# Score products moved between the value products of a step's two key tiles

## Chip, cores and metric

One core of one Trainium2 chip. The metric is the device time of one execution in microseconds (us), the median of several runs. The profile is that of one further execution, taken by the hardware profiler.

## What is computed

A perceiver block on x (2 x 512 x 512) with a context ctx (2 x 8192 x 512): cross attention, then a linear attention on x itself, then a mixture of eight experts, each on a normalised x and added to it. The loop that matters here is the cross attention, with 16 query heads of 32 columns and one key and one value of 32 columns for all heads:

```python
qh  = (layernorm(x) @ w_q).reshape(B, L, 16, 32).transpose(0, 2, 1, 3)
kvp = concatenate([ctx, ctx], 1) @ w_kv
k, v = kvp[..., :32], kvp[..., 32:]
prob = softmax(einsum('bhid,bjd->bhij', qh, k) / sqrt(32))
out  = einsum('bhij,bjd->bhid', prob, v).reshape(B, L, 512) @ w_concat
```

(Memory and input are the same context, so that each key counts twice in both sums of the softmax, and the kernel walks over the 8192 keys once.)

## The kernel before

The program is written by hand for each engine, with semaphores between them; each engine runs its own instructions in the order in which they are written.

**Steps and rounds.** A step is one head of one batch with 256 keys, as two key tiles of 128, against all 512 queries. With 2 batches, 16 heads and 32 steps to a head there are 1024 steps (`ALL_STEPS`), in 128 rounds of 8 (`NP`). Step 0 of each round belongs to one of the last two heads of a batch, which are done in full precision ("whole"); steps 1 to 7 belong to the other 14 heads. `step_at(g)` (L276) gives batch, head, step of the head and number of the head for step g.

**The chain of one step.**
- `scores(g)` (L1378, products at L1386) makes two products of 512 columns, keys against queries, into one of two pairs of PSUM banks (`2 * (g % 2)`). So it waits for the exponential of step g - 2, which read that pair (`exp_done`).
- ScalarE's `exponentials(g)` (L553, L558) waits for the scores and for a free place in `prob` (8 places, one to a step of the round; the values of step g - 8 free it), and writes the exponentials of both tiles in 32 bits.
- VectorE (L967 to L974) takes the upper 16 bits away from these and leaves the low parts in `prob_lo`. Four operations in a round: step 1 alone, then steps 2 and 3, 4 and 5, 6 and 7 together. Each waits for the exponential of its last step. Step 0 needs none.
- `values(g)` (L1418, L1433) multiplies with the values: for each key tile `a` eight products of 65 columns, four blocks of queries by high and low part. At steps 1, 2, 4 and 6 it first waits for the low parts (`lo_ready`, L1426); at the first step of a head it waits for a free output slot and clears it with one product (`clear`, L1392).
- `values_whole(g)` (L1395, L1405) is the same for step 0 of a round, in 32 bits: one product of 512 columns for each tile, that is recorded as two; it waits for `exp_done` of its own step (L1401). At two places of a batch's heads `fold_whole` (L1410, L1414) follows.
- At the end of a head ScalarE copies the sums out between two exponentials (L561 to L576).

**The order on TensorE** is written out in the loop at L1440. Five scores (`LEAD`) go ahead; then each step g issues `scores(g + 5)` and behind it `values(g)`, or `values_whole(g)` for step 0. So the scores of round r + 1, step 3, stand directly ahead of the values of round r, step 6. Where the prediction speaks of the scores of step 3 ahead of step 6, those are meant.

SP issues the DMAs. In the loop none depends on TensorE's order except the loads behind L372, which wait for the last values of the loop.

Of the kernel before, what the change touches and what calls it, by code (L numbers as in the profile page):

```python
# [24 lines left out]
def perceiver_block(nc, x, ctx_in, w_q, w_kv, w_concat, w_qkv, b_qkv, w_proj, b_proj, gate_w, w_u, w_v, w_o, out):  # L25
    B, L, D = x.shape
    M = ctx_in.shape[1]
    H = D // DH
    E, _, R = w_u.shape
    DC = D // P  # L30
    LT = L // P
# [10 lines left out]
    LEAD = 5  # L42
# [10 lines left out]
    with ExitStack() as stack:  # L53
# [112 lines left out]
        def kept(b, blk, i):  # L166

            k = b * KT + blk * (KT // 2) + 4 * i
            if FIRST_KEPT <= k < KT:
                return v_rest[:, k - FIRST_KEPT:k - FIRST_KEPT + 4]  # L170
            k -= 0 if k < FIRST_KEPT else KT - FIRST_KEPT
            return v_kept[:, k:k + 4]
# [103 lines left out]
        def step_at(g):  # L276

            r, j = divmod(g, NP)
            b, rb = divmod(r, ROUNDS // B)
            if j == 0:  # L280
                w, step = divmod(rb, STEPS)
                return b, SPLIT + w, step, b * (H - SPLIT) + w
            h, step = divmod(rb * (NP - 1) + j - 1, STEPS)
            return b, h, step, b * SPLIT + h

        ALL_STEPS = ROUNDS * NP
# [884 lines left out]
        def _(pe):  # L1171
# [172 lines left out]
            def second_batch_loaded():  # L1344

                pe.wait_ge(s["keys_loaded1"], 16 * 6)
                pe.wait_ge(s["units_loaded"], 16)
                pe.wait_ge(s["qparts_loaded1"], 16 * 12)
                pe.wait_ge(s["box_loaded1"], 32 * DC)
# [28 lines left out]
            def scores(g):  # L1378

                pe.wait_ge(s["exp_done"], g + 1)  # L1380
                b, h, step, _ = step_at(g)
                if g == ALL_STEPS // B:
                    second_batch_loaded()
                for a in range(2):
                    first = b * M + (2 * step + a) * P
                    last = nc.tensor.matmul(psum[:, 2 * (g % 2) + a, :], kparts[0:3 * DH + 2, first:first + P],  # L1386
                                            qparts[0:3 * DH + 2, b * H + h, :], start=True, stop=True)
                last.then_inc(s["scores_ready"], 1)

            def clear(bank, cols):  # L1390

                nc.tensor.matmul(psum[:, bank, 0:cols], zeros[:], kparts[0:DH, 0:cols], start=True, stop=False,  # L1392
                                 skip_group_check=True)

            def values_whole(g):  # L1395

                b, h, step, n = step_at(g)
                if step == 0:
                    pe.wait_ge(s["whole_slot_free"], n + 1)
                    clear(6 + h % 2, N_BANK)  # L1400
                pe.wait_ge(s["exp_done"], g + 3)  # L1401
                for a in range(2):
                    k = 2 * step + a
                    v = kept(b, k // (KT // 2), k % (KT // 2) // 4)[:, k % 4]
                    mm = nc.tensor.matmul(psum[2 * DH * a:2 * DH * a + DH + 1, 6 + h % 2, :], v,  # L1405
                                          prob[:, g % NP, a * N_BANK:(a + 1) * N_BANK], start=False, stop=step == STEPS - 1,
                                          skip_group_check=True)
                mm.then_inc(s["prob_slot_free"], 1)

            def fold_whole(b, h):  # L1410

                pe.wait_ge(s["whole_read"], b * (H - SPLIT) + h - SPLIT + 1)
                for t in range(LT):
                    mm = nc.tensor.matmul(psum[:, 6 + h % 2, t * OC:(t + 1) * OC], whole_out[0:3 * DH + 1, t * P:(t + 1) * P],  # L1414
                                          fold[0:3 * DH + 1], start=True, stop=True, skip_group_check=True)
                mm.then_inc(s["whole_folded"], 1)

            def values(g):  # L1418

                b, h, step, n = step_at(g)  # L1420
                if step == 0:
                    pe.wait_ge(s["out_slot_free"], n + 1)
                    clear(4 + n % 2, LT * OC)
                r, j = divmod(g, NP)
                if j in (1, 2, 4, 6):
                    pe.wait_ge(s["lo_ready"], r * (NP // 2) + j // 2 + 1)  # L1426
                hi = prob[:, j].bitcast(BF16).rearrange("p (n two) -> p n two", two=2)[:, :, 1]
                for a in range(2):
                    v = v_sb[:, b * KT + 2 * step + a, :]
                    for t in range(LT):  # L1430
                        q = slice(a * N_BANK + t * P, a * N_BANK + (t + 1) * P)
                        for lhs in (hi[:, q], prob_lo[:, j, q]):
                            mm = nc.tensor.matmul(psum[:, 4 + n % 2, t * OC:(t + 1) * OC], lhs, v, start=False,  # L1433
                                                  stop=False, skip_group_check=True)
                mm.then_inc(s["prob_slot_free"], 1)
# [2 lines left out]
            for g in range(LEAD):  # L1438
                scores(g)
            for g in range(ALL_STEPS):  # L1440
                if g + LEAD < ALL_STEPS:
                    scores(g + LEAD)
                if g % NP == 0:
                    values_whole(g)
                else:
                    values(g)
                for (b, h), last in last_step_of.items():
                    if h >= SPLIT and g == min(last + NP + NP // 2, ALL_STEPS - 1):
                        fold_whole(b, h)
# [165 lines left out]
```

## Time and profile before

| | us |
|---|---|
| median of 3 runs | 1613.36 |
| lowest, highest | 1610.6, 1618.02 |
| the profiled execution's own time | 1610.14 |
| its span, first to last instruction | 1608.4 |
| TensorE busy (PE) | 1509.9 (94%) |
| VectorE busy (DVE) | 1357.7 (84%) |
| ScalarE busy (ACT) | 1145.3 (71%) |
| mean granted TensorE clock | 0.975 |

In the rows PE is TensorE's matmul, PEld its weight load, which runs beside the matmuls, DVE is VectorE, ACT is ScalarE. Starts are in us from the span's start. "x16" is the number of instructions that a row merges. A matmul's record reaches up to the end of its results and overlaps the next one's, so that start to start tells more than busy time. What stands in brackets is the engine's idle time ahead of the instruction and what ended it. L numbers are lines of the kernel.

### The profile page before, as it was taken

To read this page: it belongs to the slowest core of one execution; us is meant where nothing else is said; L and a number is where in the kernel's file an instruction comes from. 1 tells how busy PE (TensorE), PEld (TensorE's weight loads), DVE (VectorE), ACT (ScalarE), POOL (GpSimd) and SP (SyncE) were. 2 spreads that over 40 slices of the span, in tenths; PEclk is the share of its full clock that TensorE was granted. 3 is DMA by queue.
4 is the path that set the end of the run, shared out by engine and by line. 5 is a ranking of instruction groups with operands and counts; after the bars stand their busy time and mean duration, and the time that the engine had idled before them with its cause. 6 is when DMAs were issued, how large, how long until landed. Compare 5 with 4: busy or idle time off the path is not lost.

```text
span 1608.4 us, 43453 instructions
## 1 busy us (share of the span) xinstructions
PE 1509.9 (94%) x19282; PEld 998.1 (62%) x19282; DVE 1357.7 (84%) x1164; ACT 1145.3 (71%) x1347; POOL 12.1 (1%) x37
## 2 busy tenths in 40 slices
PE   6887849999999999999999999999999979997998
PEld 4565525666666666666666666666666668876876
DVE  2675658999999999999999999999999977676666
ACT  2344448999999999999999999999999924043111
POOL 0020000000000000000000000000000000000000
PEclk9998969999999999999999999999999999999999
DMA  8744440000000000000000000000000030130001
GB/s 295 260 153 149 117 114 2 2 2 2 2 2 2 2 2 2 3 2 2 2 2 2 2 2 2 2 3 2 2 2 2 31 142 0 48 110 1 1 1 53
DMA packets 38855, 61.42 MB, mean 38 GB/s; under 512 B 3282, under 2 KB 14610, under 8 KB 38418
## 3 DMA queue, kind: packets, MB, share of 16 engines
q1 hardware_dynamic: 38676, 58.71, 11.2%
q8 instruction: 152, 2.49, 0.6%
q14 instruction: 27, 0.22, 0.0%
HBM read 51.27 MB, written 2.10 MB: 33 GB/s over the span
## 4 chain that ended last, share of the span: by engine, by line
PE 89%; DVE 6%; ACT 2%; issue 2%; DMA 2%; PEldq 0%; SPq 0%; DVEq 0%; ACTq 0%
PE psum L1386 29%; PE psum L1433 27%; PE psum L1189 12%; PE psum L1405 8%; PE psum L1218 4%; PE psum L1230 3%; DMA arena<-in_ctx_dram 1%; PE psum L1570 1%; PE psum L1572 1%; PE psum L1571 1%; PE psum L1179 1%; DVE late_parts L719 1%; PE psum L1257 1%; ACT arena L558 1%; DVE resid L1116 0%
## 5 line engine op out<-in xcount | busy, mean ns | idle before, releaser
L973 DVE TENSOR_TENSOR arena<-arena 128x2048 bf16<-128x2048 f32 (+1 forms) x512 | 1004.5, 2020 | 52.2 <-ACT arena L558 49.5
L558 ACT ACTIVATE arena<-psum 128x1024 f32<-128x1024 f32 x1024 | 967.6, 1028 | 77.7 <-PE psum L1386 77.0
L1433 PEld LDWEIGHTS psum<-arena 128*128 128x128 bf16 x14336 | 548.7, 98 | 221.4 <-DVE arena L973 36.1
L1386 PE MATMUL psum<-arena 98*128 98x512 f16 x2048 | 614.5, 381 | 10.8 <-PEq L1372 8.4
L1433 PE MATMUL psum<-arena 128*128 128x65 f16 x14336 | 585.4, 194 | 1.4 <-DVE arena L973 1.4
L1386 PEld LDWEIGHTS psum<-arena 98*128 98x128 f16 x2048 | 130.9, 98 | 124.8 <-ACT arena L558 109.5
L1189 PE MATMUL psum<-late_parts 128*128 128x512 f32 x864 | 204.3, 393 | 2.5 <-DVE late_parts L719 1.8
L1189 PEld LDWEIGHTS psum<-late_parts 128*128 128x128 f32 x864 | 162.0, 189 | 37.5 <-DVE late_parts L719 2.5
L1405 PE MATMUL psum<-arena,resid 128*33 128x512 f32 x496 | 131.4, 608 | 0.0
L1218 PE MATMUL psum<-ident,arena 128*128 128x128 f32 x512 | 71.2, 302 | 20.4 <-DMA arena<-in_ctx_dram 9.6
L1218 PEld LDWEIGHTS psum<-ident,arena 128*128 128x128 f32 x512 | 65.5, 157 | 29.2 <-issue 26.3
L670 ACT ACTIVATE arena<-psum 128x512 f32<-128x512 f32 x16 | 9.5, 598 | 95.3 <-PE psum L1189 95.3
L719 DVE TENSOR_TENSOR late_parts<-arena,late_parts 128x512 fp32r<-128x512 f32 (+1 forms) x45 | 37.6, 866 | 41.4 <-ACT late_parts L664 41.3
L736 DVE COPY arena<-psum 128x1024 f32<-128x1024 f32 x32 | 39.1, 1222 | 29.6 <-PE psum L1218 29.5
L1230 PE MATMUL psum<-arena,wkv 128*64 128x512 f32 x256 | 60.3, 613 | 0.7 <-ACT arena L448 0.7
L448 ACT COPY arena<-psum 128x1024 f32<-128x1024 f32 x32 | 32.4, 1013 | 36.6 <-PE psum L1218 36.6
L454 ACT ACTIVATE arena<-psum 128x512 f32<-128x512 f32 x16 | 9.6, 600 | 57.5 <-PE psum L1230 57.5
L1405 PEld LDWEIGHTS psum<-arena,resid 128*33 128x33 f32 x496 | 18.1, 109 | 52.0 <-issue 49.2
L743 DVE TENSOR_REDUCE kstat<-arena 128x1 f32<-128x512 f32 x16 | 11.0, 686 | 46.6 <-ACT arena L454 46.6
L1116 DVE SCALAR_TENSOR_TENSOR resid<-psum,gate,resid 128x512 f32<-128x512 f32 x64 | 43.5, 743 | 0.0
L1230 PEld LDWEIGHTS psum<-arena,wkv 128*64 128x64 f32 x256 | 17.7, 143 | 32.8 <-issue 31.9
L632 ACT ACTIVATE arena<-arena 128x512 f32<-128x512 f32 x8 | 5.1, 632 | 36.5 <-DVE arena L1049 36.5
(181 smaller groups left out, 687.7 us busy)
## 6 DMA issues: line engine op xcount, KB each, us to landing
arena<-in_ctx_dram SPq DMA_DIRECT2D x32, 1024.0 KB, 7.7
resid<-in_x_dram SPq DMA_DIRECT2D x4, 1024.0 KB, 10.5
arena<-in_L_attn_w_qkv_dram SPq DMA_DIRECT2D x3, 1024.0 KB, 7.6
arena<-arena SPq DMA_DIRECT2D x8, 256.0 KB, 4.2
arena<-in_L_ffn_Wu_dram SPq DMA_DIRECT2D x8, 256.0 KB, 5.4
arena<-in_L_ffn_Wv_dram SPq DMA_DIRECT2D x8, 256.0 KB, 5.3
arena<-in_L_ffn_Wo_dram SPq DMA_DIRECT2D x2, 1024.0 KB, 8.7
out_dram<-resid SPq DMA_DIRECT2D x8, 256.0 KB, 2.2
```

The lines of the kernel that those rows point to most:

```text
L448: nc.scalar.copy(turned[:, n % TURNED], psum[:, bank:bank + 2, :].rearrange("p a n -> p (a n)"))\
L558: nc.scalar.activation(prob[:, g % NP], psum[:, sl:sl + 2, :].rearrange("p a n -> p (a n)"), ACT.Exp, scale=SCALE).then_inc(s["exp_done"], 1)
L719: return nc.vector.tensor_tensor(dst, src, high.bitcast(F32), ALU.subtract)
L736: nc.vector.tensor_copy(turned[:, n % TURNED], psum[:, bank:bank + 2, :].rearrange("p a n -> p (a n)"))\
L973: nc.vector.tensor_tensor(prob_lo[:, first:first + size].rearrange("p a n -> p (a n)"), both, hi, ALU.subtract)\
L1116: nc.vector.scalar_tensor_tensor(resid[:, tok], psum[:, 4 + k % 4, :], gate[:, tok, e:e + 1], resid[:, tok], ALU.mult, ALU.add).then_inc(s ...
L1189: last = nc.tensor.matmul(dst, l, r, start=(n == 0), stop=(n == len(pairs) - 1))
L1218: last = nc.tensor.transpose(psum[:, banks_of("ctx", pair, f) + blk, t * P:(t + 1) * P], ctx_ring[:, (2 * pair + blk) % 4, t, f * P:(f + 1 ...
L1230: last = nc.tensor.matmul(psum[2 * DH * blk:2 * DH * (blk + 1), 6, :], wkv[:, f, :], turned[:, (DC * pair + f) % TURNED, blk * N_BANK:(blk ...
L1386: last = nc.tensor.matmul(psum[:, 2 * (g % 2) + a, :], kparts[0:3 * DH + 2, first:first + P], qparts[0:3 * DH + 2, b * H + h, :], start=Tr ...
L1405: mm = nc.tensor.matmul(psum[2 * DH * a:2 * DH * a + DH + 1, 6 + h % 2, :], v, prob[:, g % NP, a * N_BANK:(a + 1) * N_BANK], start=False, ...
L1433: mm = nc.tensor.matmul(psum[:, 4 + n % 2, t * OC:(t + 1) * OC], lhs, v, start=False, stop=False, skip_group_check=True)
```

## The change

In the seven ordinary steps of a round the scores of step g + 5 are issued behind the value products of the first key tile and ahead of those of the second. In the whole step they are issued behind its waits and its clearing product, and ahead of its two tiles' products. The products themselves, their operands and their semaphores stay as they are, and the other engines' instructions too.

```diff
@@ -1399,6 +1399,8 @@
                     pe.wait_ge(s["whole_slot_free"], n + 1)
                     clear(6 + h % 2, N_BANK)
                 pe.wait_ge(s["exp_done"], g + 3)
+                if g + LEAD < ALL_STEPS:
+                    scores(g + LEAD)
                 for a in range(2):
                     k = 2 * step + a
                     v = kept(b, k // (KT // 2), k % (KT // 2) // 4)[:, k % 4]
@@ -1426,6 +1428,8 @@
                     pe.wait_ge(s["lo_ready"], r * (NP // 2) + j // 2 + 1)
                 hi = prob[:, j].bitcast(BF16).rearrange("p (n two) -> p n two", two=2)[:, :, 1]
                 for a in range(2):
+                    if a and g + LEAD < ALL_STEPS:
+                        scores(g + LEAD)
                     v = v_sb[:, b * KT + 2 * step + a, :]
                     for t in range(LT):
                         q = slice(a * N_BANK + t * P, a * N_BANK + (t + 1) * P)
@@ -1438,8 +1442,6 @@
             for g in range(LEAD):
                 scores(g)
             for g in range(ALL_STEPS):
-                if g + LEAD < ALL_STEPS:
-                    scores(g + LEAD)
                 if g % NP == 0:
                     values_whole(g)
                 else:
```

## Rows read from the trace of the kernel before

**Rows 1.** The page's chain that ended last, share of the span by engine and line.
```profile
PE 89%; DVE 6%; ACT 2%; issue 2%; DMA 2%; PEldq 0%; SPq 0%; DVEq 0%; ACTq 0%
PE psum L1386 29%; PE psum L1433 27%; PE psum L1189 12%; PE psum L1405 8%; PE psum L1218 4%; PE psum L1230 3%; DMA arena<-in_ctx_dram 1%; PE psum L1570 1%; PE psum L1572 1%; PE psum L1571 1%; PE psum L1179 1%; DVE late_parts L719 1%; PE psum L1257 1%; ACT arena L558 1%; DVE resid L1116 0%
```
**Rows 2.** The page's 40 equal slices of the span, tenths: TensorE busy, its granted clock.
```profile
PE   6887849999999999999999999999999979997998
...
PEclk9998969999999999999999999999999999999999
```
**Rows 3.** Busy time of each engine in one window, the attention loop.
```profile
core 0: us, PE busy (x) PEld busy (x) DVE busy (x) ACT busy (x) POOL busy (x), PEclk, DMA share, GB/s
237.00:1283.00 1046.00, 1043.59 (x16856) 642.10 (x16855) 1000.74 (x511) 972.67 (x1056) 0.00 (x0) 0.99 0.01 2
```
**Rows 4.** Timeline of TensorE's matmuls, a plain round: start us, length us.
```profile
741.99 0.62 PE L1405 MATMUL psum<-arena,resid 128*33 128x512 f32 x2
...
742.45 0.60 PE L1405 MATMUL psum<-arena,resid 128*33 128x512 f32 x2
742.98 0.61 PE L1386 MATMUL psum<-arena 98*128 98x512 f16 x2
...
747.12 0.65 PE L1433 MATMUL psum<-arena 128*128 128x65 f16 x16
747.61 0.60 PE L1386 MATMUL psum<-arena 98*128 98x512 f16 x2
748.04 0.66 PE L1433 MATMUL psum<-arena 128*128 128x65 f16 x16
748.54 0.60 PE L1386 MATMUL psum<-arena 98*128 98x512 f16 x2
748.98 0.65 PE L1433 MATMUL psum<-arena 128*128 128x65 f16 x16
749.46 0.60 PE L1386 MATMUL psum<-arena 98*128 98x512 f16 x2
749.99 1.05 PE L1405 MATMUL psum<-arena,v_rest 128*33 128x512 f32 x4
750.98 0.60 PE L1386 MATMUL psum<-arena 98*128 98x512 f16 x2
```
**Rows 5.** Timeline of VectorE's low parts in the same stretch, in order of time.
```profile
745.70 2.29 DVE L973 TENSOR_TENSOR arena<-arena 128x2048 bf16<-128x2048 f32 x1
...
747.90 1.22 DVE L973 TENSOR_TENSOR arena<-arena 128x1024 bf16<-128x1024 f32 x1
...
749.30 2.29 DVE L973 TENSOR_TENSOR arena<-arena 128x2048 bf16<-128x2048 f32 x1 [0.18 <-ACT arena L558]
...
751.51 2.28 DVE L973 TENSOR_TENSOR arena<-arena 128x2048 bf16<-128x2048 f32 x1
...
753.71 2.28 DVE L973 TENSOR_TENSOR arena<-arena 128x2048 bf16<-128x2048 f32 x1
```
**Rows 6.** Who waited for whom: us in total, times, longest us.
```profile
PEld psum L1386 <- ACT arena L558: 109.5, 133, 1.2
...
DVE arena L973 <- ACT arena L558: 49.5, 115, 9.8
...
PEld psum L1433 <- DVE arena L973: 36.1, 104, 1.2
```
**Rows 7.** Timeline of ScalarE's exponentials in the same stretch.
```profile
743.62 7.50 ACT L558 ACTIVATE arena<-psum 128x1024 f32<-128x1024 f32 x8 [0.50 <-PE psum L1386]
...
748.24 1.02 ACT L558 ACTIVATE arena<-psum 128x1024 f32<-128x1024 f32 x1
```
**Rows 8.** The clearing products' line: instructions, duration ns min/median/max, first and last start.
```profile
L1392 PE MATMUL psum<-arena,zeros x32: 279/280/604, 243.0 to 1252.7; 32*128 32x260 f16 x28, 32*128 32x512 f16 x4
```

## The prediction

> **What bounds the kernel now.** I read the chain of waits first, for where the time lies. TensorE holds 89% of it, and the score products (L1386), the value products (L1433) and the whole-step products (L1405) hold 29, 27 and 8% [rows 1]: two thirds of the span is the attention loop that the diff touches. The slices say where it lies and at what clock: from the seventh slice on, and for as long as the loop lasts, TensorE is busy in nine tenths or more, with a granted clock of nine tenths or more, so at the level of 2.4 GHz [rows 2]. One window over the loop gives its length, 1046 us for 1024 steps, that is 128 rounds of 8 steps and 8.17 us a round; in it TensorE is busy 1043.6 us, VectorE 1000.7 and ScalarE 972.7 [rows 3]. Three engines are close to full, so the order on one decides what the others get, and the window alone can't say which of them bounds it.
>
> The stretch that repeats can. In a plain round TensorE goes from one set of scores behind the whole step (742.98) to the next (750.98) in 8.00 us with no hole [rows 4]: a step of scores and values takes 0.92 to 0.93 us (0.43 from scores to values, 0.49 from values to the next scores, so 0.245 for the values of one key tile), and the whole step's products hold the next scores back by 0.99 us (749.99 to 750.98). Now TensorE bounds the loop. How near the others are, the last two views tell. VectorE's low parts for steps 6 and 7 run from 745.70 to 747.99 [rows 5], and the values of step 6 start at 748.04 [rows 4], 0.05 us behind them. In the waits, the values' weight loads waited for VectorE 104 times in 128 rounds [rows 6]. So step 6 sits right on the edge of VectorE's delivery, and that nothing is lost there is because the scores of a later step (747.61) fill TensorE until the low parts land.
>
> **The change part by part.** Nothing is added or removed: the same two score products, sixteen value products and four whole-step products, on the same data. What moves is the scores of step g+5. In the seven ordinary steps they stood ahead of both key tiles and of every wait of the values; now they stand behind the first tile's eight products, and so behind that step's waits (the low parts, and at a head's start the free output slot and the clearing product). In the whole step they still stand ahead of the products, but behind a wait for an exponential that is older than the one they wait for themselves, and behind a head's clearing: I cost that at nothing. The output slots are waited for two heads late, so that wait is over long before. No DMA is issued in this loop by TensorE; SP's late loads wait for the last values and start later by what the loop grows, no more. The switches from values to scores and back are as many as before and of the kinds that [rows 4] show without a hole.
>
> What is queued behind the moved wait is what costs. Take the instance above. Before: low parts of steps 6 and 7 end at 747.99; the scores of the next round's step 3 had started at 747.61, ahead of the values that wait; their exponential starts at 748.24 and takes 1.02 [rows 7]; VectorE starts the low parts of steps 2 and 3, which need it, at 749.30, 0.04 behind it and 1.31 behind 747.99 [rows 5]. After: the values of step 6 wait for 747.99 (+0.05), the first tile runs (+0.245), then those scores, whose exponential starts 0.63 behind them (747.61 to 748.24), runs 1.02, and 0.04 later VectorE starts. That is 0.05 + 0.245 + 0.63 + 1.02 + 0.04 = 1.985 us in the place of 1.31. From that start to the end of the low parts of steps 6 and 7 VectorE needs three operations back to back (the third one's exponential comes just in time, as the second loop below shows), 749.30 to 753.71 + 2.28 = 755.99: 6.69 us [rows 5]. They close the loop: before 6.69 + 1.31 = 8.00, after 6.69 + 1.985 = 8.68 us a round.
>
> Does something else hold longer? Follow TensorE from the scores of step 7 to those of the next step 7. Exponential, low parts and the wait of step 6's values give 0.63 + 1.02 + 0.04 + 2.29 + 0.05 = 4.03, that step's first tile 0.245. Then come the next round's scores of steps 3, 4 and 5; those of 5 need the exponential of 3, which is there after 0.63 + 1.02 + 0.05 = 1.70 (TensorE's own order would take 1.60). From there the whole step 0.53 later, its 0.99, a first tile 0.245, the scores of step 6 0.43, a second and a first tile 0.49, and the scores of step 7 start: 4.03 + 0.245 + 1.70 + 0.53 + 0.99 + 0.245 + 0.43 + 0.49 = 8.66. Two loops of almost one length, so shortening one alone would give nothing; I take 8.68.
>
> Plain rounds have 8.00, the mean is 8.17; the 0.17 x 128 = 22 us above are clearings (32 of 0.28 us, [rows 8]), copies and the ends of whole heads. In the new round TensorE waits up to 0.35 us at step 4 and again at step 6 (VectorE gives a pair of low parts every 2.20 us, TensorE needs 1.85 for two steps), and what is done ahead of those waits is hidden; only what falls into the last step, the whole step or the first stays, three places of eight: 8 us (an estimate; the bounds are 0 and 22).
>
> One switch the trace does not show: from the whole-step products straight to values. From below it is the two pairs' own 2 x 0.46 us (741.99 with x2, 742.45), from above the 1.05 us to their modelled end; I take the 0.99 that scores had to wait there, as that row is the nearest [rows 4]. Both ends lie within 0.07 x 128 = 9 us; it acts only on the second loop, so from below it gives next to nothing.
>
> **The sum.** 128 x 8.68 = 1111, + 8 = 1119 us for the loop where it took 1046: +73 on the profiled execution's 1610.1 (its span of 1608.4 and 1.7 around it) gives 1683. The median of the runs lies 3.2 above that execution, so I say 1685 us.
>
> **Rivals.**
> (a) No change. TensorE's own work is conserved, and by occupancy VectorE needs 3 x 2.21 + 1.22 = 7.85 us a round, so a loop paced by the fullest engine alone stays where it is: 1610. For it: the 1000.7 of 1046. Against it: VectorE waited for ScalarE 115 times [rows 6], so what feeds it is late already. The Trainium skill's "Perfetto Trace Analysis" (Identifying the Most-Contended Engine) sets matmul busy time aside as a measure, and takes occupancy for VectorE; by it VectorE's 96% would be the limit and the order on TensorE free. Chance 0.06.
> (b) Faster. At the scores behind the whole step, the weight load waits for ScalarE in most rounds (109.5 us in 133 times, [rows 6]) and the scores start about 0.08 us after the products would let them (0.99 against 2 x 0.46). With a first tile in that place the exponential is certainly done and the weights are in: 0.08 x 128 = 10 us less, 1600. It decides only if the low parts land 0.68 us or more ahead of their values, so that the shift costs nothing; the row shows 0.05. Chance 0.04.
> (c) Only ScalarE's wait binds, because VectorE starts earlier than I follow. Exponentials come every (7.50 - 1.02) / 7 = 0.926 us [rows 7]. Behind the first scores after a whole step the sixth exponential ends at 0.63 + 5 x 0.926 + 1.02 = 6.28; the last scores ahead of the next whole step wait for it (6.33), and 0.53 + 0.99 + 0.245 later comes the next first set: 8.10, + 0.10 x 128 = 13 us, 1623. Against it is again the 0.05. Chance 0.07.
> (d) The clock. New pauses of a third of a microsecond, several in a round. Ahead of the loop one slice with TensorE at seven tenths shows the granted clock at eight, one with four tenths at six; behind it two with seven tenths show nine [rows 2]. At nine tenths through the loop a fifth of it would run at the level of 1.2 GHz, where a round of 8.00 takes 16: 128 / (0.2 / 16 + 0.8 / 8.68) = 1223 us, 1795 in all with the rest. Chance 0.02, since TensorE stays busy in some 92% (8.00 of 8.68). The Trainium skill's "TensorE: Matmul & The Clock Gate" (A second HAM failure mode) tells of kernels whose short pauses between groups let the clock swing; by it this case would be the likelier one. The loop's granted 0.99 with its pauses at whole heads speaks against it so far.
>
> **How the numbers follow.** My forecast has 0.81. Its own bounds: if the first tile is hidden after all (8.68 - 0.245), 1652; if all 22 us of head ends stay (+14) and the whole step's switch costs its upper end (+9), 1708. Range 1652 to 1708; what is left out is (a) to (d), 0.19. A measurement of this kernel can tell some 0.5% (8 us) from no change: faster 0.04, same 0.06, slower 0.90 ((c) at +0.8% and (d) among it).
>
> **What would show each step.** The loop about 1119 us long; the values' weight loads waiting for VectorE for over 80 us in place of 36.1; ScalarE's idle time in the loop up from about 73 to about 145 us; all durations as before and the clock near 1.00. In a plain round: values of step 6 start 0.05 behind the end of their low parts, the scores 0.25 behind that, and VectorE's low parts of steps 2 and 3 1.98 behind that end, with 8.68 from one to the next. I am wrong if the low parts end well ahead of the values, if the round stays near 8.0 or 8.1, or if products themselves take longer.

## The result, and the profile after

The changed kernel takes 1697.88 us (median of 4 runs, 1696.75 to 1702.23) against 1612.07 us for the kernel before (median of 4 runs): a ratio of 1.053, 95% interval 1.0496 to 1.0564, so slower by about 86 us. The forecast was 1685 us in a range of 1652 to 1708. The profiled execution took 1698.83 us, with a span of 1697.0.

The page's chain of the changed kernel, shares of the span by engine and by line (the value products stand at L1437 now, the whole step's at L1407):

```profile
PE 37%; DVE 36%; issue 16%; ACT 9%; DMA 2%; DVEq 0%; PEldq 0%; SPq 0%; ACTq 0%
DVE arena L973 30%; PE psum L1189 12%; ACT arena L558 7%; PE psum L1386 6%; PE psum L1437 6%; PE psum L1230 3%; PE psum L1218 3%; PE psum L1407 1%; DMA arena<-in_ctx_dram 1%; PE psum L1572 1%; PE psum L1574 1%; PE psum L1573 1%; DVE late_parts L719 1%; PE psum L1257 1%; DMA resid<-in_x_dram 1%
```

Against [rows 1], the loop's part of the chain has left TensorE (scores and values were 56% of the span, now 12%) and runs through VectorE's low parts, 30%, and ScalarE's exponentials, 7%. It now crosses from engine to engine. The 16% of "issue" are no wait of their own: in each round the page's chain passes for 2.16 us (790.02 to 792.18 in the round shown below) through VectorE's queue, while the low parts that started at 789.97 run.

Busy time in one window over the attention loop of the changed kernel, columns as in [rows 3]:

```profile
237.00:1370.00 1133.00, 1095.96 (x16910) 673.65 (x16909) 1012.45 (x512) 992.18 (x1058) 0.00 (x0) 1.00 0.01 3
```

The loop is 87 us longer than in [rows 3] (1133 against 1046), which is all but 2 us of the 88.6 by which the two profiled spans differ. Each window leaves out 5 us of the loop, the earlier one also the last low part (x511): from the first scores to the last values it is 1051.2 us before and 1138.2 now, the same 87. No engine has more to do. VectorE and ScalarE add 12 and 20 us of records (over the whole kernel 9.4 in L973 and 18.7 in L558), since records overlap less where the engine has to wait between them: low parts of 2.29 us start 2.20 us apart in [rows 5] where nothing is waited for. The two engines have 121 and 141 us idle where they had 45 and 73. The granted clock is 1.00. TensorE's 1096 us of "busy" hides most of its waiting, since the record of a matmul reaches into the hole behind it; the starts show the holes.

TensorE's matmuls of the changed kernel in a plain round, in order of time (start, length, with the hole that the profile names):

```profile
786.91 0.60 PE L1386 MATMUL psum<-arena 98*128 98x512 f16 x2
787.35 0.41 PE L1437 MATMUL psum<-arena 128*128 128x65 f16 x8
788.02 0.42 PE L1437 MATMUL psum<-arena 128*128 128x65 f16 x8 [0.27 <-DVE arena L973]
788.28 0.59 PE L1386 MATMUL psum<-arena 98*128 98x512 f16 x2
788.71 0.65 PE L1437 MATMUL psum<-arena 128*128 128x65 f16 x16
789.20 0.60 PE L1386 MATMUL psum<-arena 98*128 98x512 f16 x2
789.64 0.41 PE L1437 MATMUL psum<-arena 128*128 128x65 f16 x8
790.08 0.59 PE L1386 MATMUL psum<-arena 98*128 98x512 f16 x2
790.60 1.05 PE L1407 MATMUL psum<-arena,v_rest 128*33 128x512 f32 x4
791.59 0.42 PE L1437 MATMUL psum<-arena 128*128 128x65 f16 x8
791.84 0.60 PE L1386 MATMUL psum<-arena 98*128 98x512 f16 x2
...
794.13 0.81 PE L1437 MATMUL psum<-arena 128*128 128x65 f16 x16
...
796.80 0.42 PE L1437 MATMUL psum<-arena 128*128 128x65 f16 x8 [0.27 <-DVE arena L973]
797.06 0.60 PE L1386 MATMUL psum<-arena 98*128 98x512 f16 x2
```

Sixteen value products in a row are now the second tile of one step and the first of the next. At 787.35 only eight come, and the first tile of step 6 follows at 788.02, 0.67 behind where 0.25 is needed. From the scores behind it (788.28) to the same ones a round later (797.06) it is 8.78 us, against 8.00 in [rows 4]. The sixteen at 794.13 last 0.81 and not 0.65: there step 4 waits, 0.16. A third hole, 0.2, lies ahead of 790.08: the eight products from 789.64 are through after 0.25, and the scores follow 0.44 behind them. The three holes, 0.42 + 0.16 + 0.2, are the 0.78 us by which the round has grown.

VectorE's low parts and ScalarE's exponentials around that hole and a round later, two timelines of the changed kernel:

```profile
794.46 2.29 DVE L973 TENSOR_TENSOR arena<-arena 128x2048 bf16<-128x2048 f32 x1
...
798.75 2.29 DVE L973 TENSOR_TENSOR arena<-arena 128x2048 bf16<-128x2048 f32 x1 [0.86 <-ACT arena L558]
...
800.96 2.28 DVE L973 TENSOR_TENSOR arena<-arena 128x2048 bf16<-128x2048 f32 x1
...
803.24 2.29 DVE L973 TENSOR_TENSOR arena<-arena 128x2048 bf16<-128x2048 f32 x1
```
```profile
788.91 2.86 ACT L558 ACTIVATE arena<-psum 128x1024 f32<-128x1024 f32 x3 [0.34 <-PE psum L1386]
...
793.40 1.02 ACT L558 ACTIVATE arena<-psum 128x1024 f32<-128x1024 f32 x1
...
797.69 1.02 ACT L558 ACTIVATE arena<-psum 128x1024 f32<-128x1024 f32 x1 [0.34 <-PE psum L1386]
```

Read together with TensorE's rows they are the predicted loop. The low parts of steps 6 and 7 end at 794.46 + 2.29 = 796.75. The values of step 6 start at 796.80, the scores of step 3 at 797.06, their exponential at 797.69, and 0.04 behind its end (798.71) the next low parts, at 798.75: 2.00 us where [rows 5] have 1.31. The forecast was 1.985. From there to the end of the third operation, 803.24 + 2.29 = 805.53, it is 6.78 us, where I had 6.69: the third one started 2.28 behind the second and not 2.20. The one at 794.46 started 0.04 behind the exponential of 793.40. So VectorE waits there once more, and the round is 2.00 + 6.78 = 8.78.

Who waited for whom in the changed kernel: us in total, times, longest.

```profile
ACT arena L558 <- PE psum L1386: 136.4, 266, 4.5
DVE arena L973 <- ACT arena L558: 126.0, 145, 5.9
...
PEld psum L1437 <- DVE arena L973: 48.0, 122, 1.3
```

VectorE's waits for ScalarE went from 49.5 to 126.0 us [rows 6]: TensorE keeps the scores back, so ScalarE is late, so VectorE is late, so TensorE waits.

### The profile page after: what moved, and what is told of

It is laid out like the page before. It is cut to its first block, busy times and chain, and to the rows that moved or that the text cites. A ratio compares the mean times of both kernels' runs of the same rounds, so it can differ in the third digit from the quotient of the medians.

```text
span 1697.0 us, 43581 instructions
## 1 busy us (share of the span) xinstructions
PE 1564.6 (92%) x19282; PEld 1028.5 (61%) x19282; DVE 1367.6 (81%) x1164; ACT 1163.9 (69%) x1347; POOL 12.1 (1%) x37
## 4 chain that ended last, share of the span: by engine, by line
PE 37%; DVE 36%; issue 16%; ACT 9%; DMA 2%; DVEq 0%; PEldq 0%; SPq 0%; ACTq 0%
DVE arena L973 30%; PE psum L1189 12%; ACT arena L558 7%; PE psum L1386 6%; PE psum L1437 6%; PE psum L1230 3%; PE psum L1218 3%; PE psum L1407 1%; DMA arena<-in_ctx_dram 1%; PE psum L1572 1%; PE psum L1574 1%; PE psum L1573 1%; DVE late_parts L719 1%; PE psum L1257 1%; DMA resid<-in_x_dram 1%
## 5 line engine op out<-in xcount | busy, mean ns | idle before, releaser
L973 DVE TENSOR_TENSOR arena<-arena 128x2048 bf16<-128x2048 f32 (+1 forms) x512 | 1013.9, 2022 | 126.0 <-ACT arena L558 126.0
L558 ACT ACTIVATE arena<-psum 128x1024 f32<-128x1024 f32 x1024 | 986.3, 1025 | 142.9 <-PE psum L1386 136.4
L1437 PEld LDWEIGHTS psum<-arena 128*128 128x128 bf16 x14336 | 579.2, 98 | 380.0 <-issue 104.9
L1437 PE MATMUL psum<-arena 128*128 128x65 f16 x14336 | 649.6, 194 | 33.0 <-DVE arena L973 31.9
L1189 PE MATMUL psum<-late_parts 128*128 128x512 f32 x864 | 204.7, 394 | 3.8 <-DVE late_parts L719 3.1
L1407 PE MATMUL psum<-arena,resid 128*33 128x512 f32 x496 | 131.4, 608 | 0.0
L1407 PEld LDWEIGHTS psum<-arena,resid 128*33 128x33 f32 x496 | 18.1, 109 | 52.9 <-issue 52.9
L1572 PE MATMUL psum<-late_parts 128*128 128x512 f32 x64 | 27.4, 428 | 4.4 <-DVE resid L1116 4.4
```

The source lines that it names most:

```text
L558: nc.scalar.activation(prob[:, g % NP], psum[:, sl:sl + 2, :].rearrange("p a n -> p (a n)"), ACT.Exp, scale=SCALE).then_inc(s["exp_done"], 1)
L973: nc.vector.tensor_tensor(prob_lo[:, first:first + size].rearrange("p a n -> p (a n)"), both, hi, ALU.subtract)\
L1189: last = nc.tensor.matmul(dst, l, r, start=(n == 0), stop=(n == len(pairs) - 1))
L1572: nc.tensor.matmul(dst, ffs_hi[:, i % 2, rows], high, start=True, stop=False)
```

## The experiments

Times are medians beside runs of the kernel before on the same chip; a round is a plain one, from the start of the low parts of steps 2 and 3 to the next.

| kernel | us | ratio to before | 95% interval | round, us |
|---|---|---|---|---|
| before | 1612.1 | 1 | | 8.00 |
| changed | 1697.9 | 1.053 | 1.0496 to 1.0564 | 8.78 |
| step 6 alone changed | 1688.9 | 1.0474 | 1.0457 to 1.0492 | 8.70 |
| all but step 6 | 1649.2 | 1.0228 | 1.0206 to 1.0249 | 8.33 |
| behind the waits, ahead of both tiles | 1661.9 | 1.0311 | 1.0294 to 1.0328 | 8.45 |
| behind both tiles | 1764.1 | 1.0938 | 1.0915 to 1.096 | 9.28 |
| changed, whole step's own wait behind | 1689.2 | 1.0484 | 1.0469 to 1.0499 | 8.71 |
| all but steps 4 and 6 | 1645.4 | 1.0203 | 1.0187 to 1.022 | 8.28 |
| changed, six steps of lead | 1639.3 | 1.0176 | 1.0158 to 1.0194 | 8.19 |
| the same, whole step's own wait behind | 1628.5 | 1.0101 | 1.0082 to 1.0119 | 8.11 |
| before, six steps of lead | 1614.9 | 1.0019 | 1.0008 to 1.0031 | 7.99 |
| the same, copy of the fold later | 1609.2 | 0.9973 | 0.9962 to 0.9983 | 7.99 |

The theory was the loop: scores behind a wait for low parts that depend, through ScalarE and VectorE, on such scores. The rival was a cost on TensorE for each step that is split by scores, which the total would fit as well.

**Step 6 alone in the new order.** The edit to the kernel before:

```diff
-                if g + LEAD < ALL_STEPS:
+                if g + LEAD < ALL_STEPS and g % NP != 6:
                     scores(g + LEAD)
...
+                    if a and j == 6 and g + LEAD < ALL_STEPS:
+                        scores(g + LEAD)
```

> The order of before, but in step 6 of each round alone the scores stand between the two key tiles. Theory (one late set of scores closes a loop through VectorE): the loop step 6 low parts, first tile, scores of step 3, exponential, low parts is there in full, 8.68 us a round, so about 1685 us. Rival (each split of a step costs TensorE something, and all seven add up): one split of seven, (1698 - 1612) / 7 = 12 us more than before, about 1624 us.

1688.9 us, with the low parts at 698.24 and 706.94, 8.70 us apart:

```profile
698.24 7.83 DVE L973 TENSOR_TENSOR arena<-arena 128x2048 bf16<-128x2048 f32 x4 [0.86 <-ACT arena L558]
706.94 7.83 DVE L973 TENSOR_TENSOR arena<-arena 128x2048 bf16<-128x2048 f32 x4 [0.86 <-ACT arena L558]
```

One split of seven brings 77 of the 86 us. The operations run back to back (x4 in 7.83) and stand still for 0.86 once in the round, for the exponential that the scores inside step 6 feed. That settles it against the rival.

**All but step 6.** The edit to the changed kernel:

```diff
             for g in range(ALL_STEPS):
+                if g % NP == 6 and g + LEAD < ALL_STEPS:
+                    scores(g + LEAD)
...
-                    if a and g + LEAD < ALL_STEPS:
+                    if a and j != 6 and g + LEAD < ALL_STEPS:
```

> The changed order, but in step 6 alone the scores stand ahead of its wait and its values again. Theory: the loop through VectorE is open, what is left is ScalarE's wait ahead of the whole step, a round of 8.10 to 8.19 us, so 1615 to 1634 us. Rival (each split costs): six of seven stay, about 1686 us.

1649.2 us: far below the rival's 1686, but 15 us above the theory's upper end, so something was missing in it. TensorE's and VectorE's rows of this kernel, from its timeline:

```profile
874.12 7.91 DVE L973 TENSOR_TENSOR arena<-arena 128x2048 bf16<-128x2048 f32 x4 [0.42 <-ACT arena L558]
...
878.27 0.82 PE L1437 MATMUL psum<-arena 128*128 128x65 f16 x16
878.93 0.59 PE L1386 MATMUL psum<-arena 98*128 98x512 f16 x2
...
882.45 4.49 DVE L973 TENSOR_TENSOR arena<-arena 128x2048 bf16<-128x2048 f32 x2 [0.42 <-ACT arena L558]
```

Step 4 closes a loop of the same kind, one step wider. Two operations after 874.12, at 878.61 (4.49), its low parts are there; 0.32 later, behind its first tile, come the scores of step 1 (878.93), and three exponentials in a row (steps 1, 2 and 3) end 3.52 later, when VectorE starts again (882.45): 4.49 + 0.32 + 3.52 = 8.33. I had followed step 6 alone. In the changed kernel this loop is there too and is the shorter one, 8.33 against 8.78. These are readings of the rows; the run that was to show this loop by opening it, all but steps 4 and 6 below, did not.

**Behind the waits, ahead of both tiles; behind both tiles.** No step is split in either; the scores stand 0.245 us earlier and later than in the changed kernel. The edits to it:

```diff
-                    if a and g + LEAD < ALL_STEPS:
+                    if a == 0 and g + LEAD < ALL_STEPS:
```
```diff
-                    if a and g + LEAD < ALL_STEPS:
-                        scores(g + LEAD)
...
                 mm.then_inc(s["prob_slot_free"], 1)
+                if g + LEAD < ALL_STEPS:
+                    scores(g + LEAD)
```

> The scores stand behind the waits of each step, but ahead of both key tiles; no step is split. Theory: the loop through VectorE is shorter by the first tile, 8.68 - 0.245 = 8.43 us a round, about 1653 us. Rival (each split costs): nothing is split, so as before, about 1612 us.

> The scores stand behind both key tiles in each ordinary step; no step is split. Theory: the scores come a second tile later; the loop through VectorE alone gives 8.68 + 0.245 = 8.93 us (about 1717 us), the one through TensorE and the whole step 4.03 + 0.49 + 1.85 + 0.53 + 0.99 + 0.49 + 0.92 = 9.30 us, which is longer and so sets about 1763 us. Rival (each split costs): about 1612 us.

VectorE's low parts in the first and in the second of these kernels, from the start of those of steps 2 and 3:

```profile
701.84 7.83 DVE L973 TENSOR_TENSOR arena<-arena 128x2048 bf16<-128x2048 f32 x4 [0.62 <-ACT arena L558]
710.29 4.49 DVE L973 TENSOR_TENSOR arena<-arena 128x2048 bf16<-128x2048 f32 x2 [0.62 <-ACT arena L558]
```
```profile
702.50 4.50 DVE L973 TENSOR_TENSOR arena<-arena 128x2048 bf16<-128x2048 f32 x2 [1.11 <-ACT arena L558]
...
711.78 4.49 DVE L973 TENSOR_TENSOR arena<-arena 128x2048 bf16<-128x2048 f32 x2 [1.11 <-ACT arena L558]
```

Measured were rounds of 8.45 and 9.28 us (forecast 8.43 and 9.30) and times of 1661.9 and 1764.1 (1653 and 1763); of the 9 us missed in the first, the round explains 3. The time follows how late the scores come, and where no step is split it is lost all the same. The first of the two says how the 0.68 us of the moved scores divide: standing behind the wait costs 0.45 us a round (8.45 - 8.00), the first tile the rest.

**The whole step's own wait behind the scores.** In the changed kernel the scores ahead of the whole step start at 790.08, 0.15 us behind the end of their exponential (788.91 + 1.02 = 789.93), while a matmul released by VectorE starts 0.05 behind. They are the only ones that stand behind two waits in a row. The edit to the changed kernel:

```diff
-                pe.wait_ge(s["exp_done"], g + 3)
                 if g + LEAD < ALL_STEPS:
                     scores(g + LEAD)
+                pe.wait_ge(s["exp_done"], g + 3)
```

> The changed kernel, but in the whole step its own wait for an older exponential stands behind the scores, so that these scores carry one wait and not two in a row. In the changed kernel those scores start 0.144 us behind the exponential that they wait for, elsewhere 0.055. Theory (two waits in a row cost the 0.09): 0.055 there, a round of 8.69 in place of 8.78, 11 us less than the changed kernel, about 1687 us. Rival (it is the products that drain just then): no change, about 1698 us.

1689.2 us. The timeline of this kernel, ScalarE, VectorE and TensorE:

```profile
784.83 2.86 ACT L558 ACTIVATE arena<-psum 128x1024 f32<-128x1024 f32 x3 [0.27 <-PE psum L1386]
...
785.88 7.84 DVE L973 TENSOR_TENSOR arena<-arena 128x2048 bf16<-128x2048 f32 x4 [0.87 <-ACT arena L558]
785.90 0.61 PE L1386 MATMUL psum<-arena 98*128 98x512 f16 x2
...
794.59 6.70 DVE L973 TENSOR_TENSOR arena<-arena 128x2048 bf16<-128x2048 f32 x3 [0.87 <-ACT arena L558]
```

The scores at 785.90 start 0.05 behind the exponential's end (784.83 + 1.02 = 785.85), three low parts run back to back again (6.70 us), and the round is 8.71. So the wait of another step, long satisfied, cost 0.07 us a round (8.78 - 8.71) by standing directly ahead of one that was not; then the loop through VectorE binds. The intervals of the two ratios just touch (1.0469 to 1.0499 and 1.0496 to 1.0564); the rows carry this reading, and the two kernels with six steps of lead below, whose intervals lie apart. Why two waits in a row are released later is not shown.

**All but steps 4 and 6.** As the second experiment, with step 4 put back too (`j not in (4, 6)`, `g % NP in (4, 6)`).

> The changed order, but in steps 4 and 6 the scores stand ahead of their waits and values. With step 6 alone put back (the run before) the round was 8.34 us and not 8.10 to 8.19. Theory: step 4 closes a loop of the same kind, its low parts, first tile, scores of step 1, the exponentials of 1, 2 and 3, low parts of 2 and 3 and then of 4 and 5: 0.32 + 3.53 + 4.49 = 8.34; with step 4 put back too it is open, and ScalarE's wait ahead of the whole step is left, 8.19 us a round as with six steps of lead, some 1622 to 1634 us. Rival (each split costs): 1649 - (1649 - 1612) / 6 = 1643 us.

A miss: 1645.4 us and a round of 8.28, hardly less than with step 6 alone put back, and near the rival's number. Rows of TensorE and one of ScalarE from this kernel's timeline:

```profile
871.50 0.60 PE L1386 MATMUL psum<-arena 98*128 98x512 f16 x2
...
874.21 0.59 PE L1386 MATMUL psum<-arena 98*128 98x512 f16 x2
874.73 1.05 PE L1407 MATMUL psum<-arena,resid 128*33 128x512 f32 x4
875.72 0.42 PE L1437 MATMUL psum<-arena 128*128 128x65 f16 x8
875.97 0.60 PE L1386 MATMUL psum<-arena 98*128 98x512 f16 x2
...
876.61 4.84 ACT L558 ACTIVATE arena<-psum 128x1024 f32<-128x1024 f32 x5 [0.64 <-PE psum L1386]
...
878.61 0.60 PE L1386 MATMUL psum<-arena 98*128 98x512 f16 x2
879.05 0.90 PE L1437 MATMUL psum<-arena 128*128 128x65 f16 x24
879.78 0.60 PE L1386 MATMUL psum<-arena 98*128 98x512 f16 x2
```

By these rows the mixed order makes its own trouble. Where a step in the old order meets one in the new, three tiles of values (x24) lie between two sets of scores, 878.61 to 879.78, 1.17 us where 0.92 is usual. So the scores of step 2 come late, the exponential of 3, right behind that of 2, ends 2.57 later (0.63 + 0.926 + 1.02), and the scores ahead of the whole step must wait for it: 871.50 + 2.57 + 0.15 gives 874.22, the row has 874.21. From there the ring closes without VectorE: 1.76 to the scores of step 6 (875.97), 2.64 through the exponentials of 6 and 7 (from 876.61) to the scores of step 1 (878.61), and the 1.17 again, 2.71 + 1.76 + 2.64 + 1.17 = 8.28. This is worked out from one profile and was not tried by itself. That it is not the rival's cost of splitting shows in the next run, where all seven steps are split.

**Six steps of lead in the changed kernel.** `LEAD = 6` in the place of 5, nothing else; and then with the whole step's own wait behind its scores.

> The changed order with scores issued six steps ahead in place of five. Theory: the lead that the change took, 0.68 us, is given back by a step of 0.92; the low parts of step 6 then hold back the scores of step 4 and no longer those of step 3, both loops open, and what is left is ScalarE's wait ahead of the whole step, 8.10 to 8.19 us a round, 1615 to 1634 us. Rival (each split costs): all seven splits are there, about 1698 us.

> The changed order with six steps of lead, and in the whole step its own wait behind the scores. Theory: the 8.19 us a round left there hold the 0.09 of two waits in a row: 8.10, 11 us less than 1639, about 1628 us. Rival (the two waits cost only where the loop through the low parts binds): 1639 us.

1639.3 and 1628.5 us, rounds of 8.19 (low parts of one pair of steps at 903.08 and 911.27) and 8.11 (905.40 and 913.51). The first time lies 5 us above the range given, though its round does not. One step more of lead takes 59 of the 86 us away with every split in its place, and the 0.08 of the two waits goes as well. What is left, 8.11, is what rival (c) gave (8.10): ScalarE's wait ahead of the whole step alone.

**Six steps of lead in the kernel before**, and then with ScalarE's copy of a whole head's folded sums four steps later (`g == last + 2 * NP + 4`).

> The kernel before with scores issued six steps ahead in place of five. Theory: in the plain rounds TensorE's own 8.00 us stay, and only the small waits for VectorE at step 6 go (36 us of weight loads, most of them hidden): 1600 to 1612 us. Rival (VectorE's feed costs more than the plain round shows): below 1600 us.

> The kernel before with six steps of lead, and ScalarE's copy of a whole head's folded sums four steps later. With six steps of lead plain rounds went to 7.99 us, but at the ends of whole heads ScalarE waits 2.3 us for TensorE's fold, three times in the loop. Theory: these 7 us go, 1603 to 1610 us, a little below the kernel before. Rival (the folding itself costs it): 1613 to 1615 us.

The plain round goes to 7.99 us, and the time to 1614.9, slightly more than before and 3 us above the range given: a miss. In the waits of the kernel before and of these two, in this order, the copy's line is

```profile
ACT arena L575 <- PE psum L1414: 5.4, 4, 2.3
```
```profile
ACT arena L575 <- PE psum L1414: 9.0, 4, 2.3
```
```profile
ACT arena L575 <- PE psum L1414: 2.3, 1, 2.3
```

With a longer lead ScalarE reaches the copy earlier and waits longer for the fold. With the copy later three of four such waits are gone (the last is behind the loop), and the kernel takes 1609.2 us beside 1613.8 of before on the same chip: a ratio of 0.9973 with an interval below 1, a gain of 0.3% and the only version here that beats both.

## Why the prediction was right, and where it was off

- **The bound.** That TensorE's order fed the others with 0.05 us to spare was right, and it was what mattered. Rival (a) had VectorE's occupancy for it, and so had the Trainium skill's "Perfetto Trace Analysis" (Identifying the Most-Contended Engine). The trace speaks against that reading here: VectorE's share of the loop fell from 96% to 89% (1012 of 1133) while the time rose.
- **The stretch from low parts to low parts**, forecast 1.985 us in the place of 1.31: measured 2.00. The experiments on step 6 alone (8.70), behind the waits (8.45) and behind both tiles (9.28) put it on the position of the scores.
- **The second loop** was mis-sized, and this is the step that was off. I had 8.66 us for TensorE's way around the whole step, and took 8.68 from the first loop as the longer. It is 8.78: the scores ahead of the whole step start 1.80 behind those of step 3 (790.08 - 788.28) and not 1.70, since they are released 0.15 and not 0.05 behind their exponential; 0.1 x 128 = 13 of the 14 us between the 87 measured and the 73 forecast for the loop. The other terms hold, the switch from the whole step's products to values among them: 0.99 us (790.60 to 791.59), as taken. That behind this wait a second one stood was in the diff, and I costed it at nothing. With the two waits apart the first loop binds, at 8.71 where 8.68 was forecast. That the time still fell into the range was luck in part: the range had its room above for the ends of heads (+14) and that switch (+9), and neither used it. (Its lower end was 1652; 1685 less 31 for the first tile is 1654.)
- **The ends of heads** were put at 8 us over the plain rounds. The loop's 1133 less 128 x 8.78 = 1124 gives 9. The runs bear out why, as far as a comparison of kernels can: counted from one low part of step 1 to the next, what longer rounds add to plain ones is 6 us behind both tiles, 10 in the changed kernel, 12 behind the waits, and 24 with six steps of lead, against 23 before. The more TensorE waits in the plain round, the less they add.
- **Waits.** ScalarE's idle time was forecast at 145 us and is 141. The values' weight loads were to wait over 80 us for VectorE and wait 48.0: of the holes that starts show (0.42 at step 6, 0.16 at step 4), that row counts a part only. By the starts it is 0.58 x 128 = 74 us, still under 80: step 4 was put at up to 0.35.
- **A loop through step 4**, 8.33 us, was not in the prediction. It does not set the changed kernel's time, but it sets that of "all but step 6", and so the working was less complete than its result.
- **The other rivals.** (b) needed low parts that land 0.68 us ahead; it did not come. (c) is what remains once the loops are open. (d): with holes of 0.2 to 0.4 us in each round the granted clock of the loop is 1.00, at the level of 2.4 GHz, so the swing that the Trainium skill's "TensorE: Matmul & The Clock Gate" (A second HAM failure mode) tells of did not come here.

## What to carry to other kernels

Where three engines pass work around in a ring that has no slack left, moving a producer behind a wait on an in-order engine cost the whole of the shift here, once for every turn of the ring (0.68 us forecast, 0.71 measured with the two waits apart): follow the ring from that wait to the instruction that it depends on a round later, and sum it against the round. Look for the instruction that starts right behind its release (0.05 us here): its slack is gone, whatever the busy shares say. Lead in the pipeline pays for such a move: one step more, 0.92 us against the 0.68 that the move took, gave 59 of the 86 us back.

## What the runs showed of the hardware that was not expected

Scores whose own unsatisfied wait stood directly behind a second, long satisfied one started 0.15 us behind the end of what they waited for; with the two waits apart, 0.05. It is the same in each kernel whose scores ahead of the whole step wait for their exponential: 0.144 to 0.145 us in the median round where the two waits stand together (changed, all but step 6, all but steps 4 and 6, behind both tiles, six steps of lead), 0.056 where they do not (step 6 alone, and the two with the whole step's own wait behind). With six steps of lead as with five the difference came out in the time: 1697.9 to 1689.2 us with five, 1639.3 to 1628.5 with six.
